# Binary convolution block: pass-through channels on their own schedule, with their add and the second clip on GpSimd

**Profiler page.** One profiled execution on the slowest core, in us unless ns is written; L12 is line 12 of the kernel. 1 busy time (PEld: TensorE's weight loads), 2 busy tenths in 40 slices (PEclk: granted clock), 3 DMA queues, 4 the chain that ended last, 5 costly groups with the idle time before them and its releaser, 6 DMA issues. The chain is left out here.

```text
span 529.5 us, 6991 instructions
## 1 busy us (share of the span) xinstructions
PE 457.8 (86%) x2616; PEld 253.9 (48%) x2616; DVE 495.2 (94%) x390; ACT 423.9 (80%) x227; POOL 1.3 (0%) x9
## 2 busy tenths in 40 slices
PE   4997988898888888988888899888888988888680
PEld 2454544455545454545444555454544554444340
DVE  5657999999999999999999999999999999999974
ACT  2564989888888898888889988888898888886644
POOL 0000000000000000000000000000000000000000
PEclk9899999999999999999999999999999999999886
DMA  8999888999999999999999999999999999988774
GB/s 308 430 370 340 326 328 315 409 419 421 416 424 432 420 427 413 424 427 413 423 427 426 427 404 413 429 421 415 427 427 424 423 407 433 423 315 315 279 322 182
DMA packets 24424, 206.81 MB, mean 391 GB/s; under 512 B 3296, under 2 KB 3296, under 8 KB 12512
## 3 DMA queue, kind: packets, MB, share of 16 engines
q1 hardware_dynamic: 12352, 103.95, 49.7%
q10 hardware_dynamic: 12064, 102.77, 45.9%
HBM read 103.95 MB, written 102.76 MB: 390 GB/s over the span
## 5 line engine op out<-in xcount | busy, mean ns | idle before, releaser
L433 PE MATMUL conv<-packed,signs 128*128 128x392 f16 x2304 | 413.7, 335 | 54.3 <-DVE main L317 41.9
L433 PEld LDWEIGHTS conv<-packed,signs 128*128 128x128 f16 x2304 | 223.6, 98 | 234.0 <-issue 66.2
L568 ACT ACTIVATE main<-main,t 128x3136 f32<-128x3136 f32 (+1 forms) x34 | 93.7, 2755 | 60.1 <-DVE main L324 60.1
L317 DVE SCALAR_TENSOR_TENSOR main<-conv,t,main 128x1568 f32<-128x1568 f32 x64 | 118.1, 1846 | 7.0 <-PE conv L443 7.0
L324 DVE TENSOR_SCALAR main<-main,t 128x3136 f32<-128x3136 f32 (+1 forms) x66 | 122.7, 1859 | 0.3
L309 DVE SCALAR_TENSOR_TENSOR main<-low_conv,t,main 128x1568 f32<-128x1568 f16 x64 | 118.0, 1843 | 1.9 <-ACT low_conv L503 1.9
L503 ACT ACTIVATE low_conv<-conv 128x1568 f16<-128x1568 f32 x64 | 93.8, 1466 | 16.6 <-PE conv L433 12.4
L549 ACT ACTIVATE high<-main,t 128x3136 f32<-128x3136 f32 x32 | 92.7, 2897 | 12.3 <-DVE main L324 12.3
L302 DVE TENSOR_TENSOR packed<-upper,lower 128x1680 f16<-128x1680 f16 x64 | 66.0, 1031 | 8.1 <-PE conv L433 4.5
L513 ACT ACTIVATE upper<-main,t 128x1624 f16<-128x1624 f32 x31 | 51.1, 1648 | 7.4 <-DMA main<-x 5.4
L443 PE MATMUL conv<-low_conv,unpack 128*128 128x392 f16 x256 | 52.8, 328 | 3.7 <-ACT low_conv L503 3.7
(11 more groups left out here) (39 smaller groups left out, 9.7 us busy)
## 6 DMA issues: line engine op xcount, KB each, us to landing
main<-x SPq DMA_DIRECT2D x31, 1568.0 KB, 12.5
out<-main ACTq DMA_DIRECT2D x30, 1568.0 KB, 12.2
pass<-x SPq DMA_DIRECT2D x32, 784.0 KB, 15.3
main<-x SPq DMA_DIRECT2D x32, 784.0 KB, 8.0
out<-high ACTq DMA_DIRECT2D x32, 784.0 KB, 9.3
out<-pass ACTq DMA_DIRECT2D x32, 784.0 KB, 8.2
out<-main ACTq DMA_DIRECT2D x4, 784.0 KB, 3.3
main<-w SPq DMA_DIRECT2D x2, 576.0 KB, 8.4
```

The lines of the kernel that those rows point to most:

```text
L317: nc.vector.scalar_tensor_tensor(out=x_up, in0=bank_view(buffers(k, n)[0]), scalar=gain[:, k:k + 1], in1=x_up, op0=ALU.mult, op1=ALU.add). ...
L433: ins = nc.tensor.matmul(conv[b][:, chunk * BANK:chunk * BANK + CHUNK], signs[k][:, tap * P:(tap + 1) * P], window[:, :, 0:SIDE], start=(t ...
L568: nc.scalar.activation(done, done, ACT.Identity, bias=clip_bias[:, 1:2]).then_inc(out_final, 1)
```

**Old kernel.**

- time, median of 3 runs: 531.12 us (531.12 to 534.17)
- profiled execution, its own time: 531.57 us
- its span: 529.5 us
- busy: PE / DVE / ACT / POOL: 457.8 / 495.2 / 423.9 / 1.3 us
- DMA: 206.81 MB, mean 391 GB/s
- second and first clip on VectorE (L324): 66 instructions, 122.7 us
- add to the passed channels on ScalarE (L558): 32 instructions, 50.9 us

**Computes.**

```python
# x: (32, 256, 56, 56) f32; w1, w2: (128, 128, 3, 3); P = 128
x_act, x_idle = (x[:, :P], x[:, P:])
residual = x_act
out = bn(bconv3x3(x_act, w1, stride=1), ...)        # signs of x, signs of w, padding 1
out = hardtanh(out + residual)
x_idle = x_idle + move0_bias[None, :, None, None]
out = channel_shuffle(jnp.concatenate([out, x_idle], axis=1))
x_act2, x_idle2 = (out[:, :P], out[:, P:])
residual = x_act2
out = bn(bconv3x3(x_act2, w2, stride=1), ...)
out = hardtanh(out + residual)
x_idle2 = x_idle2 + move1_bias[None, :, None, None]
out = channel_shuffle(jnp.concatenate([out, x_idle2], axis=1))
```

**Modification.**

- The `pass` tiles grow from four to six. The loads of passed channels leave the rule of one image a step: eight images enter by step 4, six in every eight steps of the loop, and the last six in steps 29 to 31. SyncE issues their stores too.
- GpSimd adds `pass_add` to them, each in the step that `pass_adds` lists, once VectorE has packed that step's image of the second convolution.
- The second clip of images 0 to 29 goes from VectorE (one instruction over the tile) to GpSimd (one for each half), in the step after the sums. ScalarE's bias and the store of the output follow one step later than before (image c - 4 in step c, in place of c - 3). The last two images are clipped on VectorE as before.
- Five images, in place of six, are loaded ahead at the start, with four passed ones.

```diff
-PASS_SLOTS = 4
+PASS_SLOTS = 6
 AHEAD = 3
-AHEAD_AT_START = 6
+AHEAD_AT_START = 5
+PASS_AT_START = 4
+PASS_TURN = 6
...
+PASS_LOADS = {5: (0,), 6: (1,), 7: (2,), 9: (3,), 10: (4,), 11: (5,)}
+PASS_LAST_LOADS = {5: (0, 1), 6: (2, 3), 7: (4, 5)}
+PASS_LAST_STORES = {5: (24, 25), 7: (26, 27), 8: (28, 29)}
+PASS_HEAD_STORES = {2: (0, 1), 3: (2, 3), 4: (4, 5)}
+
+
+def passes(it, c):
+
+    if isinstance(it, int) and it == 0:
+        ks = (c + PASS_AT_START - 1 - 8,) if c else ()
+    else:
+        ks = (PASS_LAST_LOADS if isinstance(it, int) else PASS_LOADS).get(c, ())
+    return [(it * PASS_TURN + 8 + k, (8 + k) % PASS_SLOTS, it + (8 + k) // PASS_SLOTS) for k in ks]
+
+
+def pass_adds():
+
+    at = {1: [0, 1], 2: [2, 3], 3: [4], 4: [5], 5: [6], 6: [7]}
+    for turn in range(3):
+        for c, ks in PASS_LOADS.items():
+            at.setdefault(MAIN_SLOTS * turn + c + 2, []).extend(PASS_TURN * turn + 8 + k for k in ks)
+    for c, ks in PASS_LAST_LOADS.items():
+        at.setdefault(MAIN_SLOTS * 3 + c + 2, []).extend(PASS_TURN * 3 + 8 + k for k in ks)
+    return at
...
+            def store_pass(n, slot):
+                dst = out[bass.ds(n, 1), :, 3, :].rearrange("o i (h q) -> (o i) h q", h=2)
+                sp.dma_start(dst, pass_tile[slot][:, :]).then_inc(pass_out[slot], 16)
...
-                if image(it, c + 1) is not None and not (peeled and c + 1 < PASS_SLOTS // 2):
-                    load_pass(it, c + 1, reused=not peeled or c + 1 >= PASS_SLOTS)
+                if isinstance(it, int):
+
+                    for n in (PASS_HEAD_STORES if peeled else PASS_LAST_STORES).get(c, ()):
+                        sp.wait_ge(pass_added, n + 1)
+                        store_pass(n, n % PASS_SLOTS)
+                for n, slot, turn in passes(it, c):
+                    if not isinstance(it, int):
+
+                        sp.wait_ge(pass_added, n - 1)
+                    load_pass(n, slot, turn, reused=not peeled or n >= PASS_SLOTS)
+                    if not isinstance(it, int):
+                        store_pass(n - 2, (slot - 2) % PASS_SLOTS)
+            for n in (IMAGES - 2, IMAGES - 1):
+                sp.wait_ge(pass_added, n + 1)
+                store_pass(n, n % PASS_SLOTS)
 
...
                 if ahead is not None:
                     scale_lower(ahead)
-                if last is not None:
-                    clip(1, tile[:, :], (low_summed, last), (up_summed, last))
                 if ahead is not None:
                     pack(0, ahead)
...
-                    slot, turn = pass_slot(it, c - 1)
-                    act_engine.wait_ge(pass_in[slot], turn * 16 + 16)
-                    nc.scalar.activation(pass_tile[slot][:, :], pass_tile[slot][:, :], ACT.Identity,
-                                         bias=pass_add).then_inc(pass_added, 1)
-                if last is not None:
+                done = image(it, c - 4)
+                if done is not None and not in_halves(done):
+                    act_engine.wait_ge(clipped_low, done + 1)
+                    act_engine.wait_ge(clipped[1], done + 1)
+                    tile = main[main_slot(it, c - 4)[0]]
+                    nc.scalar.activation(tile[:, :], tile[:, :], ACT.Identity,
+                                         bias=clip_bias[:, 1:2]).then_inc(out_final, 1)
+                if in_halves(last):
+                    if last == IMAGES - 2:
+
+                        act_engine.wait_ge(out_final, ended(done))
+                        store_out(done, main_slot(it, c - 4)[0], 0, SIDE)
                     tile = main[main_slot(it, c - 3)[0]]
-                    parts = (rows(tile, HROWS, HROWS), rows(tile, 0, HROWS)) if in_halves(last) else (tile[:, :],)
-                    for part, done in enumerate(parts):
+                    for part, half in enumerate((rows(tile, HROWS, HROWS), rows(tile, 0, HROWS))):
                         if part == 1 and is_last(before):
 
                             round_low(1, before, reused=True)
-                        act_engine.wait_ge(clipped[1], ended(last, part))
-                        nc.scalar.activation(done, done, ACT.Identity,
+                        act_engine.wait_ge(clipped_half, ended(last, part) - (IMAGES - 2))
+                        nc.scalar.activation(half, half, ACT.Identity,
                                              bias=clip_bias[:, 1:2]).then_inc(out_final, 1)
-                        if in_halves(last):
-                            act_engine.wait_ge(out_final, ended(last, part))
-                            store_out(last, main_slot(it, c - 3)[0], (1 - part) * HROWS, HROWS)
+                        act_engine.wait_ge(out_final, ended(last, part))
+                        store_out(last, main_slot(it, c - 3)[0], (1 - part) * HROWS, HROWS)
                 if before is not None and not is_last(before):
                     round_low(1, before, reused=last is not None)
-                if leaving is not None:
-                    act_engine.wait_ge(pass_added, leaving + 1)
-                    store_pass(leaving, pass_slot(it, c - 1)[0])
-                if last is not None and not in_halves(last):
-                    act_engine.wait_ge(out_final, ended(last))
-                    store_out(last, main_slot(it, c - 3)[0], 0, SIDE)
+                if done is not None and not in_halves(done) and not in_halves(last):
+                    act_engine.wait_ge(out_final, ended(done))
+                    store_out(done, main_slot(it, c - 4)[0], 0, SIDE)
...
+            def clip_half(part, summed, n):
+                pool.wait_ge(summed[1], n + 1)
+                return nc.gpsimd.tensor_scalar(part, part, high[:, 1:2], low[:, 1:2], ALU.min, ALU.max)
+
+            pool.wait_ge(s_params, 1)
+            adds = pass_adds()
+            for c in range(1, IMAGES + 2):
+                n = c - 4
+                if 0 <= n < IMAGES - 2:
+                    tile = main[n % MAIN_SLOTS]
+                    if c <= IMAGES:
+
+                        pool.wait_ge(low_summed[0], c)
+                    clip_half(rows(tile, HROWS, HROWS), low_summed, n).then_inc(clipped_low, 1)
+                    clip_half(rows(tile, 0, HROWS), up_summed, n).then_inc(clipped[1], 1)
+                for n in adds.get(c, ()):
+                    slot = n % PASS_SLOTS
+                    pool.wait_ge(pass_in[slot], n // PASS_SLOTS * 16 + 16)
+                    if c >= 2:
+
+                        pool.wait_ge(packed_ready[1], c - 1)
+                    nc.gpsimd.tensor_scalar(pass_tile[slot][:, :], pass_tile[slot][:, :], pass_add, None,
+                                            ALU.add).then_inc(pass_added, 1)
```

More of the change, by code:

```diff
@@ L103, in high_slot @@
     return c % HIGH_SLOTS, it * (MAIN_SLOTS // HIGH_SLOTS) + c // HIGH_SLOTS
-def pass_slot(it, c):
-    return c % PASS_SLOTS, it * (MAIN_SLOTS // PASS_SLOTS) + c // PASS_SLOTS
+PASS_LOADS = {5: (0,), 6: (1,), 7: (2,), 9: (3,), 10: (4,), 11: (5,)}
[16 more added lines that the diff above has]
+    return at
 def binary_block(nc, x, w1, w2, params, out):
@@ L182, in binary_block @@
         clipped = [sem(f"clipped{k}") for k in (1, 2)]
+        clipped_low = sem("clipped_low")
+        clipped_half = sem("clipped_half")
         moved = sem("moved")
@@ L209, in load_act, with load_pass @@
                 sp.dma_start(main[slot][:, :], src).then_inc(act_in[slot], 16)
-            def load_pass(it, c, reused=True):
-                slot, turn = pass_slot(it, c)
+            def load_pass(n, slot, turn, reused=True):
                 if reused:
                     sp.wait_ge(pass_out[slot], turn * 16)
-                src = x[bass.ds(image(it, c), 1), P + HALF:2 * P, :].rearrange("o i (h q) -> (o i h) q", h=2)
+                src = x[bass.ds(n, 1), P + HALF:2 * P, :].rearrange("o i (h q) -> (o i h) q", h=2)
                 sp.dma_start(pass_tile[slot][:, :], src).then_inc(pass_in[slot], 16)
@@ L235, in _ @@
                 load_act(0, c, reused=False)
-                if c - 2 < PASS_SLOTS // 2:
-                    load_pass(0, c - 2, reused=False)
+                load_pass(c - 2, c - 2, 0, reused=False)
+            load_pass(PASS_AT_START - 1, PASS_AT_START - 1, 0, reused=False)
             for it, c in steps(sp.Fori, MAIN_SLOTS, head=MAIN_SLOTS - AHEAD, turns=3, count=IMAGES + 1):
@@ L256, in _ @@
             for s in range(PASS_SLOTS):
-                sp.wait_ge(pass_out[s], 16 * (IMAGES // PASS_SLOTS))
+                sp.wait_ge(pass_out[s], 16 * len(range(s, IMAGES, PASS_SLOTS)))
             for s in range(MAIN_SLOTS):
@@ L318, in sum_up, with clip @@
                                                op0=ALU.mult, op1=ALU.add).then_inc(up_summed[k], 1)
-            def clip(k, part, *sums):
+            def clip(k, part, *sums, signal=None):
                 for summed, n in sums:
@@ L324, in clip @@
                 nc.vector.tensor_scalar(part, part, high[:, k:k + 1], low[:, k:k + 1],
```

(9 more changed lines are left out.)

**Outcome.** Change in run time: +16.8%.

The changed kernel takes 620.92 us (median of 4 runs, 619.04 to 623.34), against 531.13 us before: a ratio of 1.1676, interval 1.1618 to 1.1734. It is 90 us slower, where 514 us were forecast.

What follows compares the result with a forecast made beforehand. VectorE and DMA were taken to fill the 15.3 us step; both falling leaves 14.4 us, plus 0.4 us contention 14.8 us. 0.5 us saved over 29 steps is 14 us, plus a little from opening steps: 514 us, range 501 to 550.

Steps and rivals of the forecast that it cites:

- That VectorE's clip leaves, 1.91 us a step: VectorE in the loop: moving the second clip away takes 1.91 us off each step, so 13.3 us a step stay.
- all limits would fall to 14.4 us a step: Loop step: with both limits lower, TensorE's 14.0 us and DMA's 14.2 us set it, 14.4 us with small waits.
- That contention costs 0.4 us a step: VectorE in the loop: operations slowed by GpSimd's clips starting with its takes and first clip; 0.4 us a step allowed, giving 14.8 us.
- The prediction's strongest way to slower: GpSimd and VectorE exclude each other at SBUF: 16.3 us a step, 560 us; any slowdown over 1% had chance 0.29.
- That GpSimd needs 1.5 us for half an image: GpSimd: 0.84 ns an element, about 1.5 us a half image, 4.2 us a step in all, so it keeps up.
- That DMA falls to 14.2 us a step: DMA in the loop: transfers fall from 6.42 to 6.02 MB a step, which at 423 GB/s is 14.2 us.

**Why the prediction was wrong.**

**Main cause.** GpSimd's clips and adds over whole tiles in SBUF make VectorE wait, and VectorE was the full engine. With these clips and adds cut to one column, all else as changed, the kernel took 534.7 us in place of 620.9: 86 of the 90 us. Three kinds of VectorE's instructions grew at unchanged work in the changed kernel: the pack (it adds two halves of signs into the tile that TensorE reads) from 1031 to 1674 ns, the lower take (it turns half an image into signs) from 1061 to 2180 ns, and the lower sum (it adds a half of the convolution's result to its residual) from 1843 to 2481 ns. That is 118 us together, against some 52 us that the clip gave back. With the clips whole and the adds on one column the kernel took 586.6 us, and the adds on top brought it to 620.9.

**That VectorE's clip leaves, 1.91 us a step: right, and worth little.** The gain was booked as if all limits would fall to 14.4 us a step. In the kernel before with that clip cut to one column, the time was 527.6 us, 0.9% less: the DMA engines stayed at a share of 1.01, and VectorE waited 32.9 us for data.

**That contention costs 0.4 us a step: the step that failed.** The prediction foresaw slower VectorE operations and allowed 0.4 us for them without working it out from a row. The traces show 1.24 + 1.28 us for two clips and 1.6 us for an add, 2.5 us and in three steps of four 4.1 us, all on the full engine. The step grew from 15.3 to 18.0 us. The prediction's strongest way to slower, GpSimd and VectorE excluding each other at SBUF, named this mechanism and undersized it: 16.3 us a step and 560 us. Even that lay outside the stated range, which ended at 550 us.

**That GpSimd needs 1.5 us for half an image: near for the clip, wrong for the add.** In the run with the adds cut to one column, two whole clips took 3.26 us together, 1.6 us each, while VectorE stood idle. Beside a working VectorE a clip is recorded with 3.23 us, waits included. The add is recorded with 4.36 us on the mean, and never with less than 4.23. A slope from two instructions of 64 and 128 elements, of another operation and of two data types, hit the one and missed the other. GpSimd kept up nonetheless, with 54% busy.

**Which instructions suffer.** The upper sum, whose one operand lies in PSUM, stayed at 1844 ns beside the add. The lower sum and the pack have both inputs in SBUF and grew. The take is a one-input instruction, runs at 1.5 elements a ns against 0.85 of the sums, and grew too. But not every instruction that can suffer does: in the loop each GpSimd instruction lengthened one of VectorE. The upper take and VectorE's own clip lay inside the record of the two GpSimd clips and kept their 1.06 and 1.91 us, and the lower take and the pack behind them paid. Where VectorE's clip did stand beside two adds in a row, with the second clip put back on VectorE, it took 5.72 us. The Trainium skill, page "SBUF — State Buffer", section "Who interferes with whom", says that VectorE and GpSimd share one port pair under an exclusive lock, which VectorE's two-port modes and its instructions with two SBUF inputs need; the trace agrees on who is stretched. It also says that the pair is held for the whole instruction. The records do not bear this out in length: the lower sum began inside the add's record at 317.38 us and ended 0.71 us after the record's end at 320.10 us, though it needs 1.84 us alone. Either the add let go before its record ends, or the record runs on after the add; no run tells which.

**TensorE's clock: not foreseen.** Late packs lengthened TensorE's gap from 1.40 to 2.74 us, and the mean granted clock fell from 0.983 to 0.913. With the clips whole and the adds on one column, 16 matmuls after such a gap took 2.91 us in one step, at a granted clock of 1.00, and 4.16 us in another, at 0.68. Steps of the second kind lasted 17.8 to 18.0 us and not 16.5: 1.2 to 1.5 us each, in 11 of 31 steps. Some of the 17.5 us that VectorE waited more for TensorE in the changed kernel is likely of this kind; its share was not isolated, and no run shows what decides whether the clock falls.

**That DMA falls to 14.2 us a step: wrong, a second term that was mis-sized.** The transfers of the loop fell from 6.42 to 6.02 MB a step, but the rate fell with them: in the run with GpSimd's work on one column it was 390 GB/s from 200 to 300 us, against 423 before, so that 6.02 MB took 15.4 us and the kernel 534.7 us. So even without contention nothing would have been gained. Two steps in eight carry no passed image, the other six carry what they did: one step in four lasted 14.03 us, the others 14.8 to 16.5. After a step without a passed image, the DMA engines fell to 0.3 busy and 136 GB/s for a moment, and VectorE still waited for the channels of x that enter the second convolution, 33.7 us over the run. With the output stored a step earlier the time was 538.5 us, so the later store is not what held it. What would use the gap was not tried.

**What to carry to other kernels.**

Before moving work to GpSimd beside a full VectorE, price what it adds to VectorE's instructions, not GpSimd's own time: here each clip of half a tile lengthened one of them by some 1.25 us and each add one by 1.6 us, so two half clips took 1.91 us off VectorE and put 2.5 us on. Those lengthened had two SBUF inputs or ran faster than the sums do (1.5 elements a ns against 0.85 here). ScalarE, 80% busy and off the path, had done the add without lengthening any of them. Whether GpSimd's work placed beside the upper sums alone, which did not suffer, would have been free was not tried. And where two resources are both full, relieve one alone in a trial first: it shows what that one can bring, here 0.9%.

**What the runs showed that had not been expected.**

- The same stretching costs anything from nearly nothing to its whole length: the adds cost 1.5 us in all where VectorE had been waiting for data (534.7 to 536.2 us), and 1.6 us in each of their steps where it was full.
- GpSimd waits as well: two clips of one column took 3.88 us beside VectorE's takes and clip, and 0.66 us beside an idle VectorE.
- A GpSimd add over 1568 elements, one operation, takes longer (4.23 us at the least) than a clip with two (1.6 us beside an idle VectorE); no run tells why.
- Equal gaps of 2.74 us ahead of TensorE were followed by 16 matmuls at full speed (2.91 us, granted clock 1.00) or partly at the lower level (4.16 us, 0.68); which one came varied from step to step in one run.
